# Six-block transformer stack, first attention: output bias as a product, seven weight splits moved to ScalarE and VectorE, key copies one unit later

**Profiler page.** The page is one execution under the profiler, slowest core; times in us unless marked ns, Lnnn a source line. Parts: engine busy times, 40 slices in busy tenths (PEclk is TensorE's granted clock), DMA queues, the critical chain, the costliest instruction groups (busy, mean ns, idle before and its releaser), DMA issues. The chain is left out here.

```text
span 1678.9 us, 22758 instructions
## 1 busy us (share of the span) xinstructions
PE 1584.1 (94%) x8504; PEld 1269.8 (76%) x8504; DVE 983.7 (59%) x1948; ACT 657.6 (39%) x1193; POOL 202.6 (12%) x146
## 2 busy tenths in 40 slices
PE   8688799999999999999889999999999999989998
PEld 6566587787788778776777788788878877767876
DVE  5997767756766776677433542452553346246655
ACT  4476434333433443433233322332332323426541
POOL 8321130000000000000340000000000000703330
PEclk9899999999999999999999999999999999999999
DMA  6011011101110110100111110110110100202231
GB/s 229 30 38 40 15 49 63 51 13 39 38 51 2 63 51 13 39 13 26 45 52 38 41 48 13 50 51 12 50 60 15 38 13 25 77 10 77 77 90 50
DMA packets 26023, 75.44 MB, mean 45 GB/s; under 512 B 3888, under 2 KB 4624, under 8 KB 25680
## 3 DMA queue, kind: packets, MB, share of 16 engines
q1 hardware_dynamic: 25552, 73.16, 13.2%
q0 software_dynamic: 384, 1.05, 0.2%
HBM read 72.10 MB, written 2.10 MB: 44 GB/s over the span
## 5 line engine op out<-in xcount | busy, mean ns | idle before, releaser
L83 PE MATMUL bankY<-sb_Dwo,sb_DoT 128*128 128x512 f32 x768 | 194.0, 402 | 0.3 <-DVE sb_DoT L1082 0.3
L83 PE MATMUL bankY<-sb_Bwo,sb_BoT 128*128 128x512 f32 x768 | 193.0, 400 | 0.2 <-DVE sb_BoT L1082 0.2
L83 PE MATMUL bankA<-sb_xT,sb_Bwq 128*128 128x512 f32 x768 | 190.4, 397 | 0.9 <-issue 0.9
L83 PE MATMUL bankA<-sb_xT,sb_Dwq 128*128 128x512 f32 x768 | 189.9, 396 | 0.0
L83 PEld LDWEIGHTS bankY<-sb_Dwo,sb_DoT 128*128 128x128 f32 x768 | 141.0, 189 | 42.3 <-issue 13.3
L83 PEld LDWEIGHTS bankY<-sb_Bwo,sb_BoT 128*128 128x128 f32 x768 | 140.6, 189 | 42.0 <-issue 13.2
L83 PEld LDWEIGHTS bankA<-sb_xT,sb_Bwq 128*128 128x128 f32 x768 | 142.3, 188 | 35.2 <-issue 4.0
L83 PEld LDWEIGHTS bankA<-sb_xT,sb_Dwq 128*128 128x128 f32 x768 | 142.2, 188 | 34.0 <-issue 2.7
L1013 DVE TENSOR_TENSOR sb_BqT<-bankA,sb_Btable 128x512 f32<-128x512 f32 x64 | 44.3, 692 | 150.3 <-ACT sb_Bsw L910 150.3
L1049 DVE TENSOR_TENSOR sb_xtok<-sb_xtok,bankY 128x512 f32<-128x512 f32 x128 | 87.2, 681 | 54.0 <-PE bankY L83 53.9
L910 ACT ACTIVATE sb_Bsw<-bankA 64x512 f32<-64x512 f32 x160 | 94.7, 592 | 54.9 <-PE bankA L83 51.7
(11 more groups left out here) (277 smaller groups left out, 2968.2 us busy)
## 6 DMA issues: line engine op xcount, KB each, us to landing
sb_raw<-in_w_attn SPq DMA_DIRECT2D x80, 512.0 KB, 3.5
sb_raw<-in_q_gu SPq DMA_DIRECT2D x22, 256.0 KB, 2.7
sb_raw<-in_q_d SPq DMA_DIRECT2D x11, 256.0 KB, 2.7
sb_raw<-in_wqk SPq DMA_DIRECT2D x8, 256.0 KB, 2.6
sb_rawx<-in_xT SPq DMA_DIRECT2D x4, 512.0 KB, 5.7
sb_raw<-in_ctxT SPq DMA_DIRECT2D x4, 512.0 KB, 6.2
sb_xtok<-in_x_tok SPq DMA_DIRECT2D x1, 2048.0 KB, 13.1
sb_raw<-in_ctx_tok SPq DMA_DIRECT2D x4, 512.0 KB, 3.8
```

The lines of the kernel that those rows point to most:

```text
L83: last = nc.tensor.matmul(out, lhs, rhs, start=start and i == 0, stop=stop and i == len(pairs) - 1)
```

**Starting point.**

| | before |
|---|---|
| median of 3 runs | 1679.96 us (1678.95 to 1680.19) |
| the profiled execution, its own time | 1680.69 us |
| its span in the trace | 1678.9 us |
| TensorE matmul (PE) busy | 1584.1 us, 94% |
| VectorE (DVE) busy | 983.7 us, 59% |
| ScalarE (ACT) busy | 657.6 us, 39% |
| GpSimd (POOL) busy | 202.6 us, 12% |
| granted TensorE clock, mean | 0.984 |

**Computes.**

```python
def attention(hidden_states, w_attn, b_attn, w_proj, b_proj):
    qkv = hidden_states @ w_attn + b_attn
    q, k, v = jnp.split(qkv, 3, axis=-1)              # each [16, 64, 32, 16]
    scores = jnp.einsum('bqhd,bkhd->bhqk', q, k) * (1.0 / 16)
    scores = jnp.where(causal, scores + slopes * rel, -jnp.inf)
    attn = jax.nn.softmax(scores, axis=-1)
    out = jnp.einsum('bhqk,bkhd->bqhd', attn, v).reshape(B, S, 512)
    return out @ w_proj + b_proj

x = _layernorm(x + attention(x, ...))                 # then five more blocks
```

**Patch.** Three things are changed, all in the first attention. The bias of the output projection is no longer added to the eight tiles of x; it is split into two rows of a 96-row tile of zeros, and one product with a tile of ones opens each output bank. The last seven weight splits leave GpSimd: ScalarE copies the high part after the exponential of units 1, 3, 6, 8, 11, 14 and 16, and VectorE subtracts the low part at the start of the unit after. The four copies that spread keys by head follow in the unit after the keys are moved out of PSUM (outside the first chunk).

```diff
--- before.py
+++ after.py
@@ -203,7 +203,7 @@
     v_raw = [sem(f"A_vraw{k}") for k in range(KC)]; w_raw = raw_of["A"]
     w_high = sem("A_whigh"); w_low = sem("A_wlow"); zeroed = sem("A_zeroed"); v_zero = sem("A_vzero")
     in_xT = [sem(f"A_inxT{k}") for k in range(KC)]; in_high = sem("A_inhigh"); in_low = sem("A_inlow"); in_tok = sem("A_intok")
-    clamped = sem("A_clamped"); gathered = sem("A_gathered"); small = sem("A_small"); pbias = sem("A_pbias")
+    clamped = sem("A_clamped"); gathered = sem("A_gathered"); small = sem("A_small"); pbias = sem("A_pbias"); pones = sem("A_pones")
     a_ready = sem("A_aready"); v_early = sem("A_vearly"); v_late = sem("A_vlate"); first = sem("A_first")
     k_moved = sem("A_kmoved"); k_done = sem("A_kdone"); q_done = sem("A_qdone")
     s_ready = sem("A_sready"); st = softmax_stages("A")
@@ -225,7 +225,7 @@
         kt = sb(mem, "Akt", [P, KC, 2, S])
         first_o = sb(mem, "AfirstO", [P, NT, P])
         alibi = sb(mem, "Aalibi", [P, KC, D])
-        bqk = sb(mem, "Abqk", [P, 2, KC]); bv = sb(mem, "Abv", [P, KC]); bp = sb(mem, "Abp", [P, D])
+        bqk = sb(mem, "Abqk", [P, 2, KC]); bv = sb(mem, "Abv", [P, KC]); ones = sb(mem, "Aones", [96, P], F32R); bp = sb(mem, "Abp", [96, D], F32R); bpr = sb(mem, "Abpr", [33, D])
         pos = sb(mem, "Apos", [P, NT], I32); row = sb(mem, "Arow", [P, NT], U32)
         own = sb(mem, "Aown", [P, 4])
         sc = [sb(mem, f"Asc{i}", [P, HEADS, S]) for i in range(3)]
@@ -237,7 +237,8 @@
 
         flat = lambda ws: [w[:].rearrange("p k n -> p (k n)") for w in ws]
         order = [("qk", 0), ("qk", 1)] + [("v", k) for k in range(KC)] + [("c", 0), ("c", 1), ("qk", 2), ("qk", 3), ("c", 2), ("p", 0), ("p", 1)]
-        order += [("qk", i) for i in range(4, 2 * KC)] + [("c", 3)]
+        order += [("qk", 4), ("qk", 5), ("c", 3), ("qk", 6), ("qk", 7)]
+        IN_LOOP = {1: ("p", 0), 3: ("p", 1), 6: ("qk", 4), 8: ("qk", 5), 11: ("c", 3), 14: ("qk", 6), 16: ("qk", 7)}
         through_raw = [x for x in order if x[0] != "v"]
 
         def place(x):
@@ -288,7 +289,8 @@
                     load(("v", k))
                 for dst, name in ((bv, "bv"), (alibi, "alibi"), (ident, "ident"), (pos, "pos")):
                     sp.dma_start(dst[:], io[name]).then_inc(small, 16)
-                sp.dma_start(bp[:], io["bp"].to_broadcast([P, D])).then_inc(small, 16)
+                for r in (0, 32):
+                    sp.dma_start(bpr[r:r + 1], io["bp"]).then_inc(small, 16)
                 load(("c", 0))
                 sp.dma_start(xtok[:], io["x_tok"]).then_inc(in_tok, 16)
                 for x in through_raw[3:]:
@@ -300,7 +302,7 @@
                 nc.gpsimd.memset(zero[:], 0.0).then_inc(zeroed, 1)
                 nc.gpsimd.memset(epsilon[:], EPS).then_inc(zeroed, 1)
                 pool.wait_ge(zeroed, 2)
-                for n, x in enumerate(order):
+                for n, x in enumerate(order[:order.index(IN_LOOP[1])]):
                     kind, i = x
                     at, _, dst = place(x)
                     if kind == "v":
@@ -310,8 +312,6 @@
                         pool.wait_ge(w_raw[m % NRAW], 16 * (m // NRAW + 1))
                     if kind == "qk" and i >= 2:
                         pool.wait_ge(a_ready, banks_before(i // 2 - 1, 3 + i % 2))
-                    elif kind == "p" and i == 0:
-                        pool.wait_ge(a_ready, 4 + NT)
                     high_part(dst[0], at).then_inc(w_high, 1)
                     pool.wait_ge(w_high, n + 1)
                     nc.gpsimd.tensor_tensor(dst[1], at, f32(dst[0]), ALU.subtract).then_inc(w_low, 1)
@@ -323,6 +323,10 @@
                         pool.wait_ge(w_low, n + 1)
                         nc.gpsimd.memset(v_blocks(HIGH, 0), 0.0).then_inc(v_zero, 1)
                         pool.wait_ge(v_zero, 2)
+                        nc.gpsimd.memset(f32(ones[:]), 1.0).then_inc(pones, 1)
+                        pool.wait_ge(pones, 1)
+                        nc.gpsimd.memset(f32(bp[:]), 0.0).then_inc(pones, 1)
+                        pool.wait_ge(pones, 2)
                 pool.wait_ge(clamped, 1)
                 pool.wait_ge(a_ready, banks_before(KC, 0))
                 for t in range(NT):
@@ -407,7 +411,10 @@
                     else:
                         pe.wait_ge(y_done, t - 1)
                     pe.wait_ge(e_low, 2 * (t + 1))
-                    product(bankY[t % 2][:], [x for k in range(KC - 1) for x in three([w[:, k, :] for w in oS[t % 2]], [w[:, k, :] for w in wbig])], stop=False)
+                    if t == 0:
+                        pe.wait_ge(pbias, 3)
+                    product(bankY[t % 2][:], [(ones[:], bp[:])], stop=False)
+                    product(bankY[t % 2][:], [x for k in range(KC - 1) for x in three([w[:, k, :] for w in oS[t % 2]], [w[:, k, :] for w in wbig])], start=False, stop=False)
 
                 def output_last(t):
                     pe.wait_ge(o_low, t + 1)
@@ -417,7 +424,7 @@
                     values(t)
                     if 3 <= t < 3 + AHEAD:
                         scores(t - 3)
-                pe.wait_ge(small, 80)
+                pe.wait_ge(small, 96)
                 for n in range(UNITS):
                     pe.wait_ge(st["prob"], n + 1)
                     if n >= 2:
@@ -462,6 +469,9 @@
                     nc.scalar.activation(kt[LOW], src[LOW], ACT.Identity, bias=bqk[LOW, 1, c:c + 1]).then_inc(k_moved, 1)
                     for e in range(2):
                         nc.scalar.activation(kt[HIGH, :, e, :], src[HIGH, :, 1 - e, :], ACT.Identity, bias=bqk[HIGH, 1, c:c + 1]).then_inc(k_moved, 1)
+
+                def keys_by_head(c, h):
+
                     act.wait_ge(k_moved, 3 * (2 * c + h + 1))
                     if c:
                         act.wait_ge(s_ready, NT * (c - 1) + KC * (h + 1))
@@ -503,12 +513,28 @@
                     nc.scalar.activation(oS[t % 2][0][:, 0, :], first_o[:, t, :], ACT.Copy).then_inc(e_high, 1)
                     nc.scalar.activation(oS[t % 2][0][:, 1:KC - 1, :], V[:, 0:KC - 2, t, :], ACT.Copy).then_inc(e_high, 1)
 
+                def weights_high(x):
+                    kind, i = x
+                    at, _, dst = place(x)
+                    m = through_raw.index(x)
+                    act.wait_ge(w_low, order.index(x))
+                    act.wait_ge(w_raw[m % NRAW], 16 * (m // NRAW + 1))
+                    if kind == "qk":
+                        act.wait_ge(a_ready, banks_before(i // 2 - 1, 3 + i % 2))
+                    elif kind == "p" and i == 0:
+                        act.wait_ge(a_ready, 4 + NT)
+                    nc.scalar.activation(dst[0], at, ACT.Copy).then_inc(w_high, 1)
+
                 act.wait_ge(first, 32)
                 act.wait_ge(zeroed, 4)
                 for h in range(2):
                     keys(0, h)
+                    keys_by_head(0, h)
                     queries(0, h)
-                act.wait_ge(small, 80)
+                act.wait_ge(small, 96)
+                act.wait_ge(pones, 2)
+                for r in (0, 32):
+                    nc.scalar.activation(bp[r:r + 1, :], bpr[r:r + 1, :], ACT.Copy).then_inc(pbias, 1)
                 exp(0)
                 values(4)
                 exp(1)
@@ -525,9 +551,13 @@
                         ln_roots(act, 0, 0)
                     if n + 2 < UNITS:
                         exp(n + 2)
+                    if n in IN_LOOP:
+                        weights_high(IN_LOOP[n])
                     if n % 2 == 0 and 2 <= n <= LAST_CHUNK:
                         c, i = (n - 2) // NT + 1, (n - 2) % NT // 2
                         (queries if i % 2 else keys)(c, i // 2)
+                    if n % 4 == 3 and n < LAST_CHUNK:
+                        keys_by_head(n // NT + 1, n % NT // 4)
                     if n >= LAST_CHUNK - 1 and n - LAST_CHUNK + 1 < NT:
                         split_early(n - LAST_CHUNK + 1)
                 move(UNITS - 1)
@@ -586,21 +616,27 @@
 
                 def residual(t):
                     dve.wait_ge(y_ready, t + 1)
-                    dve.wait_ge(pbias, t + 1)
                     nc.vector.tensor_tensor(xtok[:, t, :], xtok[:, t, :], bankY[t % 2][:], ALU.add).then_inc(y_done, 1)
                     dve.wait_ge(y_done, t + 1)
                     ln_follow(dve, 0, t)
 
-                dve.wait_ge(small, 80)
+                dve.wait_ge(small, 96)
                 nc.vector.tensor_scalar(row[:], pos[:], 0, ROPE_ROWS - 1, ALU.max, ALU.min).then_inc(clamped, 1)
                 for t in range(4):
                     values(t)
                 in_turns(front(0))
                 in_turns(front(1), back(0))
+                dve.wait_ge(pbias, 2)
+                nc.vector.tensor_tensor(bp[32:33, :], bpr[32:33, :], f32(bp[32:33, :]), ALU.subtract).then_inc(pbias, 1)
                 dve.wait_ge(in_tok, 16)
-                for t in range(NT):
```

(8 more changed lines are left out.)

**Predicted.** VectorE was taken to set the pace up to the attention loop's first units and to stay close to full inside it. The sum 1680 - 12 + 2 + 2 = 1672 was shaded to 1670 us, 8 times in 10 between 1663 and 1676.

**After the run.** The changed kernel takes 1677.05 us, the kernel before 1680.41 us (medians of 20 executions each). That is less than half of the 10 us forecast, and just outside the range of 1663 to 1676 us.

What follows compares the result with a forecast made beforehand.

Steps and rivals of the forecast that it cites:

- Eight bias additions leave VectorE, 12 us won: Before attention unit 1: without the additions, 11 us of TensorE's wait and 1 us for the clock go, 12 us in all.
- In the loop GpSimd's splits no longer slow VectorE, 7 us back: Attention loop: taking splits from GpSimd shortens VectorE's 32 scalings by 0.14 us and 32 subtractions by 0.10, about 7 us.
- the low parts' own time on VectorE, 7 us: Attention loop: three low parts at 1.3 us and four at 0.68 us put back about 7 us on VectorE.
- Each also waits for a high part that ScalarE begins only after its exponential, which I price at 0.5 to 1 us each, 4 us together: Attention loop: each low part on VectorE waits for ScalarE's high part, 0.5 to 1 us each, 4 us together.
- The rival named in advance: Attention loop: each low part stops VectorE 2 us beyond its own time, paid in full; about 1684 us; slower given 0.03.
- Key copies one unit later, 2 us back: Attention loop: copying keys one unit later flattens ScalarE's longest unit and returns about 2 us.
- the loop was forecast 2 us longer: Attention loop as a whole: text says it loses 2 us net, after split relief, low parts, their waits and key copies.
- The bias product in the last chunk, 2 us of 3.2: Last attention chunk: eight added matmuls, about 0.4 us each, with TensorE and VectorE nearly full; 2 us of 3.2 charged.
- The rest of the kernel moves up unchanged: Behind the first attention: everything later only starts earlier, with no gain or loss of its own.
- Shading the sum down by 2 us for other waits: Whole kernel: the sum of 1672 us lowered to 1670, since VectorE's freed time also makes up other waits.

**Why the forecast of 1670 us missed, and what made the 3.5 us.**

The main cause of the small gain is the move of seven weight splits to ScalarE and VectorE. Their low parts stood ahead of the softmax steps in VectorE's program, and VectorE is the chain that TensorE follows, at 3.12 us for a unit without a gap. Each low part stopped that chain for the wait for ScalarE's high part and for its own time: 9.3 and 6.5 us in all. With the splits put back on GpSimd alone the kernel was 12.8 us faster than before, with them moved 3.5 us: the move costs 9.3 us. With only the order changed, low parts behind the softmax steps, it was 13.1 us faster than before. A second loss, 2.5 us in the trace, has nothing to do with the splits: two jumps back in a later loop, whose code was moved by the 17 instructions that the bias product adds to TensorE's program.

Point by point:

- Eight bias additions leave VectorE, 12 us won: right. TensorE's wait of 11.4 us went, the clock stayed at its full level from 40 to 60 us, and unit 1 follows unit 0 by 5.8 us in place of 19.5, which is 13.7 us. The low clock, 13.7 us at 1.2 GHz in the kernel before (52.2 to 65.8 us), is gone from there; its share of the gain isn't separated. What the forecast left out is that the additions had filled the time of GpSimd's splits, so that the units which take their place meet them. With the bias product alone the loop took 3.0 us more.
- In the loop GpSimd's splits no longer slow VectorE, 7 us back, and the low parts' own time on VectorE, 7 us: both right as busy time (6.4 and 6.5 us).
- "Each also waits for a high part that ScalarE begins only after its exponential, which I price at 0.5 to 1 us each, 4 us together": this term failed. The waits were 9.3 us, 1.0 us before each of the three wide parts and 1.2 to 2.3 us before each of the four narrow ones, and none was absorbed: with the low parts behind the softmax steps they were gone, and the loop took 9.7 us less. ScalarE's own operation took 0.62 or 1.04 us; where ScalarE had fallen behind, VectorE waited up to 2.3 us. The rival named in advance, 2 us of waiting each and a chain that pays it in full, had the mechanism right, but the waits were 1.3 us on average.
- Key copies one unit later, 2 us back: the right mechanism, mis-sized. Seven ScalarE instructions in a row held up the next exponential, 2.1 to 2.2 us in units 5, 13 and 21 of the kernel before. Over the whole attention VectorE waited 7.5 us for exponentials there, and 1.3 us in the changed kernel. With the copies put back the changed kernel lost 5 us; with the splits on GpSimd they are worth 7.3 us in the loop.
- So the loop was forecast 2 us longer (-7 + 7 + 4 - 2) and came out 4.5 us longer. In the same terms the traces give -6.4 + 6.5 + 9.3 - 5.1 = 4.3 us: the waits were 5.3 us dearer than priced, and that the key copies gave back 3 us more hid over half of it, by luck. Built up from the kernel before it is +3.0 for units beside GpSimd, -7.3 for the key copies, +8.8 for the moved splits.
- The bias product in the last chunk, 2 us of 3.2: 1.4 us in the trace (0.8 to 2.4 us over the six kernels traced with it). The eight products took 3.9 us, 492 ns each, where 0.4 us each was priced.
- "The rest of the kernel moves up unchanged": this step failed too. Seventeen more instructions in TensorE's program moved the code of a later loop, and of 6.6 us won by the end of the first attention some 2.5 went at two jumps back, with stalls of 1.43 and 1.70 us. The kernel before with 17 idle instructions added lost 3.5 us (2.0 to 5.0), 1.8 us of it at the two jumps by its trace, and the changed kernel with 150 added lost both stalls and ran from the first branch to the third in 288.1 us in place of 291.9. So the cause of the stalls is shown, and their size in the median only within that interval.
- Shading the sum down by 2 us for other waits had no row behind it, and no run shows such a gain.

By the profiled executions the account is -13.7 + 4.5 + 1.4 + 1.2 (the later start) + 2.5 = -4.1 us for a span 3.7 us shorter; the remaining 0.4 us lies in smaller shifts further on. The later start goes with a weight load that landed late in that execution, as it did in the kernel before with 17 instructions added; why it lands late there wasn't settled.

**What to carry to other kernels.**

Where one engine is the chain with no gap, work that it takes over goes behind the steps that others wait for, where its input is ready. The busy time was 6.5 us, the wait in front of it 9.3 us. And compare with not moving the work at all: left on GpSimd, the splits cost no more than in the best order tried here (12.8 against 13.1 us won). Time won early in a kernel puts the following work beside other neighbours: read what ran beside the stretch that falls away. And when the number of instructions ahead of a loop changes, look at the loop's branch in the trace before a difference of some us is put down to the change itself.

**What the runs showed of the hardware.**

- A jump back of TensorE's loop takes 3.3 to 3.7 us with three packets of instructions fetched in the 10 us behind it, or 0.2 us with none, for the same body, by where the code lies. The first hides behind queued matmuls but for 0.4 to 2 us.
- Behind 4 of the 12 stalls of over 1 us at these jumps TensorE's clock fell to 1.2 GHz for 3.4 us. With the splits back on GpSimd TensorE stood 1.98 us until 386.6 us, and was busy in all of the 3.4 us from 388.1 on at half the clock; in the changed kernel it stood 1.43 and 1.70 us, and the clock didn't fall.
- A semaphore increment takes 0.15 us of TensorE's sequencer: 150 ran from 0.8 to 23.6 us and held the first matmul until 23.88 us.
- Beside a GpSimd split, a VectorE operation with both inputs in SBUF takes up to 2.9 us in place of 0.69, and even one of a single row took 2.35 us in place of 0.68.
